# Group normalisation in three runs about a pivot, with the K tiles ahead of the Q tiles

### What does this kernel compute?

```python
xg = x.reshape(B, 32, C // 32, L)                      # C = 512, L = 1024
xn = ((xg - mean(xg)) * rsqrt(var(xg) + 1e-5)).reshape(B, C, L) * gn_w + gn_b
q, k, v = split(w_qkv @ xn + b_qkv)                    # 8 heads of 64 channels
weight = softmax(q.T @ k / 8, over the queries)
h = w_proj @ (v @ weight.T) + b_proj
x = x + h
...
```

### What was edited?

- The group statistics go in three runs: chunk 0, chunk 1, and chunks 2 and 3. The mean of the channels' means of the first 512 positions is the pivot of a group; it is made as soon as these statistics are there. Deviations are taken about it. The products of variances, of deviations and of squared deviations follow each other without a step of VectorE between their results; the variance is the mean of the squares less the square of the mean deviation.
- `gmat` is loaded between chunk 0 and chunk 1 of x and has a semaphore of its own.
- ScalarE, GpSimd and VectorE normalise chunk 0 ahead of chunk 1; GpSimd makes the low part of chunk 0's second half, which VectorE made before. VectorE makes both low parts of chunk 1 behind the shift of chunks 2 and 3. The first copy of V weights on ScalarE comes behind the normalisation of chunks 2 and 3.
- The prologue on TensorE begins with the K tiles of chunks 0 and 1; the Q tiles follow. It ends with two passes of the second Q tile and two of the second K tile.

The hunks left out rename small tiles, add the semaphore, and raise one wait of the load queue from 1 to 2.

```diff
--- before
+++ after
@@ -177,16 +177,16 @@
 SPLIT_MEANS = 3
 LAST_PARTS = (slice(0, HALF // 2), slice(HALF // 2, HALF))
 
-EARLY_WARM_UP = (10, 4)
-WARM_UP_BESIDE_STATISTICS = (2, 3, 2, 2)
-WARM_UP = (3, 9)
+RUNS = ((0,), (1,), (2, 3))
+AGGREGATED, DEVIATED, SPREAD, SQUARED, VARIED, CENTRE, SCALED, SHIFTED = range(1, 9)
+GN_STEPS = SHIFTED
 
 
 SCALED_BY_ACT = (1, 2, 3, 7)
 SCALED_BY_DVE = (4, 6, 5)
 XN_HI_ORDER = (0, 1, 2, 3, 4, 6, 5, 7)
-XN_LO_DVE = (1, 2, 3, 4, 6, 5, 7)
-GN_STEPS = 9
+XN_LO_POOL = (0, 1)
+XN_LO_DVE = (2, 3, 4, 6, 5, 7)
 
 
 def program(nc, x, w_qk, w_v, w_proj, b_v0, vectors0, group_mean,
...
@@ -309,6 +309,7 @@
         tile_ps = [fill_ps[0][:, :], fill_ps[1][:, :], pv_ps[:, 0:HALF], pv_ps[:, HALF:L]]
         main_ps = [fill_ps[0][:, :], fill_ps[1][:, :], s_ps[0][:, 0:HALF], s_ps[0][:, HALF:L]]
         rows_ps = s_ps[1][:, 0:HALF]
+        pivot_ps, dev_ps, spread_ps = s_ps[0][:, 0:CH], s_ps[1][:, 0:CH], s_ps[1][:, HALF:HALF + CH]
 
         last_ps = [main_ps[MAIN_BANK["Y", 7]][:, 0:HALF // 2], rows_ps[:, 0:HALF // 2]]
         var_ps = s_ps[1][:, HALF:HALF + 16].rearrange("p (j n) -> p j n", n=4)
...
@@ -389,9 +391,9 @@
 
         @block.sync
         def _(sp):
-            for i in range(2):
-                sp.dma_start(x_in[:, i, :], x[i, :, :]).then_inc(x_loaded[i], 16)
-            sp.dma_start(gmat[:, :], group_mean).then_inc(const_loaded, 16)
+            sp.dma_start(x_in[:, 0, :], x[0, :, :]).then_inc(x_loaded[0], 16)
+            sp.dma_start(gmat[:, :], group_mean).then_inc(gmat_loaded, 16)
+            sp.dma_start(x_in[:, 1, :], x[1, :, :]).then_inc(x_loaded[1], 16)
             sp.dma_start(bias0[:, :, :], vectors0).then_inc(const_loaded, 16)
             sp.dma_start(raw_qk[:, 0, 1, :, :], w_qk[0, 1, :, :, :]).then_inc(k0_loaded, 16)
             for i in range(2, CH):
...
@@ -467,8 +469,8 @@
                     if t in PROLOGUE:
                         n = 2 * c + half
                         pe.wait_ge(xn_hi, XN_HI_ORDER.index(n) + 1)
-                        if 2 in passes and n == 0:
-                            pe.wait_ge(xn_lo_pool, 1)
+                        if 2 in passes and n in XN_LO_POOL:
+                            pe.wait_ge(xn_lo_pool, XN_LO_POOL.index(n) + 1)
                         elif 2 in passes:
                             pe.wait_ge(xn_lo, XN_LO_DVE.index(n) + 1)
 
@@ -600,71 +602,74 @@
 
             def warm_up(count):
                 for _ in range(count):
-                    pe.matmul(pv_ps[:, HALF:HALF + P], warm[:, :], warm[:, :], start=True, stop=True)
-
-            def group_tile(g, column, values):
-
-                pe.wait_ge(gn_chain, GN_STEPS * g + (1, 5)[column])
-                pe.matmul(s_ps[column][:, 2 * g:2 * g + 2], gmat[:, :], values, start=True, stop=True).then_inc(gn_tile, 1)
-
-            def group_means(g):
-                group_tile(g, 0, mv[:, 2 * g:2 * g + 2, 0])
-
-            def group_spreads(g):
-                group_tile(g, 1, spread[:, 2 * g:2 * g + 2])
-
-            three, last = PROLOGUE[:3], PROLOGUE[3]
-
-            def prologue(tiles, c, n):
-                for t in tiles:
-                    fill_tile(t, [c], (n,))
-
+                    pe.matmul(s_ps[0][:, HALF:HALF + P], warm[:, :], warm[:, :], start=True, stop=True)
+
+            def group_pivot(r):
+
+                at = slice(RUNS[r][0], RUNS[r][-1] + 1)
+                pe.wait_ge(gmat_loaded, 16)
+                pe.wait_ge(stats_done, 2 * RUNS[r][-1] + 1)
+                pe.matmul(pivot_ps[:, at], gmat[:, :], st[:, at, 0, 1], start=True, stop=True).then_inc(gn_tile, 1)
+
+            def group_moments(r):
+
+                at = slice(RUNS[r][0], RUNS[r][-1] + 1)
+                pe.wait_ge(gn_chain, r * GN_STEPS + AGGREGATED)
+                pe.matmul(spread_ps[:, at], gmat[:, :], mv[:, at, 1], start=True, stop=False)
+                pe.wait_ge(gn_chain, r * GN_STEPS + DEVIATED)
+                pe.matmul(dev_ps[:, at], gmat[:, :], neg_dev[:, at], start=True, stop=True).then_inc(gn_tile, 1)
+                pe.wait_ge(gn_chain, r * GN_STEPS + SPREAD)
+                pe.matmul(spread_ps[:, at], gmat[:, :], dev2[:, at], start=False, stop=True).then_inc(gn_tile, 1)
+
+            def prologue(tiles, c, *passes):
+                for n in passes:
+                    for t in tiles:
+                        fill_tile(t, [c], (n,))
+
+            k_first, q_first, q_second, k_second = PROLOGUE
             pe.wait_ge(warm_set, 1)
-            warm_up(EARLY_WARM_UP[0])
+            warm_up(10)
             pe.wait_ge(x_loaded[0], 16)
-            warm_up(EARLY_WARM_UP[1])
-            for n in range(2):
-                pe.wait_ge(stats_done, n + 1)
-                warm_up(WARM_UP_BESIDE_STATISTICS[n])
+            warm_up(4)
+            group_pivot(0)
+            warm_up(3)
+            group_moments(0)
+            warm_up(5)
             pe.wait_ge(x_loaded[1], 16)
-            warm_up(WARM_UP_BESIDE_STATISTICS[2])
-            pe.wait_ge(stats_done, 3)
-            warm_up(WARM_UP_BESIDE_STATISTICS[3])
-            pe.wait_ge(const_loaded, 32)
-            group_means(0)
-            warm_up(WARM_UP[0])
-            group_spreads(0)
-            warm_up(WARM_UP[1])
-
+            warm_up(4)
+            group_pivot(1)
+            warm_up(5)
+            group_moments(1)
+            warm_up(5)
+            prologue([k_first], 0, 0)
+            warm_up(3)
+            prologue([k_second], 0, 0)
+            warm_up(5)
+            prologue([k_first, k_second], 0, 1)
+            prologue([k_first], 1, 0, 1)
+            prologue([k_second], 1, 0, 1)
+            prologue([k_first], 0, 2)
+            group_pivot(2)
+            warm_up(4)
+            prologue([k_second], 0, 2)
+            group_moments(2)
             for c in range(2):
-                for t in (three[0], last):
-                    for n in range(2):
-                        prologue([t], c, n)
-            group_means(1)
-            prologue(three[:1], 0, 2)
+                prologue([q_first, q_second], c, 0)
             for c in range(2):
-                prologue(three[1:2], c, 0)
-            group_spreads(1)
-            for c in range(2):
-                prologue(three[2:], c, 0)
-            for c in range(2):
-                prologue(three[1:], c, 1)
-            early, late = three[:2], [three[2], last]
-            prologue(early[1:], 0, 2)
-            prologue(late, 0, 2)
-            prologue(early, 1, 2)
-            prologue(late, 1, 2)
-            for n in range(2):
-                prologue(early, 2, n)
-            for n in range(2):
-                prologue(early, 3, n)
-            for t in early:
+                prologue([q_first, q_second], c, 1)
+            prologue([q_first, q_second], 0, 2)
+            prologue([k_first, q_first], 1, 2)
+            prologue([k_second, q_second], 1, 2)
+            for c in range(2, CH):
+                prologue([k_first, q_first], c, 0, 1)
+            for c in range(2, CH):
+                prologue([q_second], c, 0, 1)
+            for t in (k_first, q_first):
                 for c in range(2, CH):
                     prologue([t], c, 2)
-            for t in late:
-                for c in range(2, CH):
-                    for n in range(2):
-                        prologue([t], c, n)
+            for c in range(2, CH):
+                prologue([k_second], c, 0, 1)
+            for t in (q_second, k_second):
                 for c in range(2, CH):
                     prologue([t], c, 2)
 
@@ -971,18 +976,22 @@
             def xn_whole(n):
                 normalised(n // 2, xn_scaled[:, n // 2, cols(n % 2)], n % 2).then_inc(x_scaled_act, 1)
 
+            act.wait_ge(gn_chain, SHIFTED)
+            xn_high(0)
             qk_weight_high(0, 1)
-            act.wait_ge(gn_chain, GN_STEPS)
-            for n in range(4):
-                xn_high(n)
+            xn_high(1)
+            act.wait_ge(gn_chain, GN_STEPS + SHIFTED)
+            xn_high(2)
+            xn_high(3)
+            xn_whole(1)
+            xn_whole(2)
             qk_weight_high(0, 0)
-            for n in range(1, 4):
-                xn_whole(n)
-            wv_high(0, 1)
-            act.wait_ge(gn_chain, 2 * GN_STEPS)
+            xn_whole(3)
+            act.wait_ge(gn_chain, 2 * GN_STEPS + SHIFTED)
             for n in XN_HI_ORDER[4:]:
                 xn_high(n)
             xn_whole(7)
+            wv_high(0, 1)
             act.wait_ge(const_made, 2)
             for t in PROLOGUE[:3]:
                 qk_tile(t)
@@ -1228,43 +1237,58 @@
             nc.vector.memset(warm[:, :], 0.0).then_inc(warm_set, 1)
             nc.vector.memset(neg_half[:, :], -0.5).then_inc(const_made, 1)
             nc.vector.memset(nf4_zero[:, :], 0.0).then_inc(nf4_zero_set, 1)
-            def statistics(i):
+            def statistics(i, halves=(0, 1)):
                 dve.wait_ge(x_loaded[i], 16)
```

(138 more changed lines are left out.)

### What did one profiled run look like?

The page is one execution under the profiler, slowest core; times in us unless marked ns, Lnnn a source line. Parts: engine busy times, 40 slices in busy tenths (PEclk is TensorE's granted clock), DMA queues, the critical chain, the costliest instruction groups (busy, mean ns, idle before and its releaser), DMA issues.

```text
span 346.1 us, 5674 instructions; the slowest of 8 cores (344.9 to 346.1 us)
## 1 busy us (share of the span) xinstructions
PE 339.3 (98%) x1982; PEld 236.9 (68%) x1982; DVE 264.6 (76%) x431; ACT 179.2 (52%) x427; POOL 168.3 (49%) x294
## 2 busy tenths in 40 slices
PE   7999999999999999999999999999999999999996
PEld 7777676675555556555355477788888778888785
DVE  2796656878888878677898499879985375489896
ACT  1586466445777768767787835513362232225110
POOL 0325153856877667676446424866091500056520
PEclk9999999999999999999999999999999999999999
DMA  7977000000016000000710015000021000000024
GB/s 178 270 223 244 2 1 2 1 2 0 2 29 217 0 0 3 1 2 0 242 62 2 1 56 188 0 2 0 0 81 44 1 2 0 0 2 0 0 91 153
DMA packets 5787, 18.21 MB, mean 53 GB/s; under 512 B 1024, under 2 KB 1536, under 8 KB 4864
## 3 DMA queue, kind: packets, MB, share of 16 engines
q1 hardware_dynamic: 5760, 17.86, 16.0%
HBM read 15.76 MB, written 2.10 MB: 52 GB/s over the span
## 4 chain that ended last, share of the span: by engine, by line
PE 88%; DVE 3%; ACT 3%; issue 2%; DMA 2%; POOL 1%; SPq 0%; POOLq 0%; DVEq 0%; ACTq 0%
PE fill L451 21%; PE scores L451 19%; PE scores L539 12%; PE pv_ps L552 8%; PE fill L552 8%; PE pv_ps L517 6%; PE pv_ps L451 6%; DMA x_in<-in_x 2%; ACT probs L999 2%; PE fill L517 2%; PE pv_ps L769 1%; DVE neg_max L1173 1%; PE scores L729 1%; PE scores L720 1%; ACT wv L966 0%
## 5 line engine op out<-in xcount | busy, mean ns | idle before, releaser
L999 ACT ACTIVATE probs<-scores,neg_max 128x512 f32<-128x512 f32 x128 | 86.4, 686 | 54.2 <-DVE neg_max L1176 41.0
L1176 DVE TENSOR_REDUCE neg_max<-scores 128x2 f32<-128x1024 f32 x48 | 57.4, 1216 | 15.9 <-PE scores L539 15.6
L539 PE MATMUL scores<-qq,kk 64*128 64x512 f32 x384 | 53.0, 403 | 0.4 <-ACT probs L999 0.2
L539 PEld LDWEIGHTS scores<-qq,kk 64*128 64x128 f32 x384 | 34.3, 184 | 22.7 <-issue 11.8
L1684 POOL TENSOR_TENSOR max_shift<-joint_max,neg_max 128x4 f32<-128x4 f32 x32 | 14.1, 439 | 39.0 <-DVE joint_max L1183 38.8
L552 PE MATMUL pv_ps<-probs,vs 128*64 128x512 f32 x128 | 30.0, 601 | 0.1
L552 PE MATMUL fill<-probs,vs 128*64 128x512 f32 x128 | 29.8, 600 | 0.3 <-POOL vs L1710 0.2
L1780 POOL TENSOR_TENSOR total<-tok 128x512 f32<-128x512 f32 x4 | 6.1, 1520 | 41.9 <-DVE tok L1562 32.1
L1173 DVE TENSOR_REDUCE neg_max<-scores 128x1 f32<-128x512 f32 x32 | 19.9, 684 | 8.4 <-PE scores L539 8.4
L1710 POOL TENSOR_TENSOR vs<-v_sb,factor 128x128 f32<-128x128 f32 x64 | 24.6, 405 | 2.5
L999 ACT ACTIVATION_READ_ACCUMULATOR probs<-scores,neg_max 128x1 f32 x128 | 25.8, 201 | 0.0
(11 more groups left out here) (217 smaller groups left out, 698.5 us busy)
## 6 DMA issues: line engine op xcount, KB each, us to landing
x_in<-in_x SPq DMA_DIRECT2D x4, 512.0 KB, 7.8
raw_qk<-in_w_qk SPq DMA_DIRECT2D x8, 256.0 KB, 14.2
wkv_raw<-in_w_kv SPq DMA_DIRECT2D x1, 2048.0 KB, 9.2
x_res<-in_x SPq DMA_DIRECT2D x4, 512.0 KB, 7.3
out<-tok SPq DMA_DIRECT2D x7, 256.0 KB, 2.2
raw_v<-in_w_v SPq DMA_DIRECT2D x1, 1024.0 KB, 13.5
raw_p<-in_w_proj SPq DMA_DIRECT2D x1, 1024.0 KB, 7.0
nf_q<-in_qidx SPq DMA_DIRECT2D x1, 1024.0 KB, 9.1
```

What stands on the lines that cost most here:

```text
L539: mm = pe.matmul(s_ps[half][:, cols(h)], kk[rows, pair % 2, a, s * P:(s + 1) * P], qq[rows, pair % 2, m, cols(half)], start=(n == 0), stop ...
L999: nc.scalar.activation(probs[at][:, h, cols(half)], s_ps[half][:, cols(h)], ACT.Exp, bias=neg_max[:, at, half, h:h + 1], accum_out=row_sum ...
L1176: nc.vector.tensor_reduce(neg_max[:, k % DEEP, half, :], s_ps[half][:, :].rearrange("p (h n) -> p h n", h=2), AX_X, ALU.max, negate=True). ...
```

### How fast was the old version?

| | before |
|---|---|
| median of 3 executions | 347.44 us (347.37 to 347.82) |
| the profiled execution's own time | 348.15 us |
| its span (slowest core) | 346.1 us |
| span of the 8 cores | 344.9 to 346.1 us |
| granted TensorE clock of the cores | 0.998 to 1.0 |
| TensorE busy | 339.3 us (98%) |
| VectorE busy | 264.6 us (76%) |
| ScalarE busy | 179.2 us (52%) |
| GpSimd busy | 168.3 us (49%) |
| x chunk 0, chunk 1 landed | 5.67 us, 8.37 us |
| shift of chunks 0 and 1 started | 12.71 us |
| first prologue matmul | 13.86 us |
| shift of chunks 2 and 3 started | 19.45 us |
| first scores | 26.43 us |
| first V tile's products | 28.02 us |

### Did it help?

The kernel now needs 1.3% more time.

The changed kernel takes 352.13 us as the median of 4 executions, against 347.40 us before: the ratio is 1.013, with a 95% interval of 1.0113 to 1.0146. It is slower by about 4.7 us. One of its executions took 400 us with one half of the chip disturbed and is left out of the ratio; the other three took 352.11 to 352.15 us. The profiled executions themselves took 348.15 us before and 352.11 us after, so 4.0 us of the difference can be looked for in the two traces.

What follows compares the result with a forecast made beforehand. It took TensorE, busy 98% of the span, as the bound. Prologue +0.3, evictions +0.4 and V weights +0.3 made +1.0 us, taken as +0.8 with some absorbed: 348.2 us, range 347.0 to 349.3.

Steps and rivals of the forecast that it cites:

- The new chain for chunk 1 saves a trip, its shift comes at about 13.0 us instead of 12.87: Chunk 1's statistics chain: about 0.5 us saved, against later data and statistics split by chunk 0; shift about 13.0, before 12.87.
- Chunk 0 gets its shift near 9.7 us, so the first eight products end about 1.6 us earlier: Start of the prologue: chunk 0's early shift, near 9.7 us, lets the first eight products end at 15.1 us.
- The lead that the prediction let be lost again: Prologue: the 1.6 us lead goes as 16 products wait for Q's weights (16.7 us), then chunk 1's low parts.
- strongest way to the other side: Chain of chunks 2 and 3 runs 1 us earlier, 1.6 us lead reaches the scores, end at 346.3 us; faster 0.13.
- The shift of chunks 2 and 3 stays bound by its own statistics, 19.4 against 19.6: VectorE's chain for chunks 2 and 3: their own statistics set the shift, done at 19.4 us against 19.6.
- The low parts of chunk 1 come behind that shift, then 26 products of 0.227: Rest of the prologue: two low parts of 0.65 us after 19.4 reach 20.7, then 26 products end it at 26.7.
- The forecast of +0.3 for the prologue's end: End of the 48 prologue products: 26.7 us against 26.4 before.
- The second Q tile ends too late, its evictions hold the first scores by 0.4 us: Prologue's end: Q tile done two products before the end, not six; two 0.7 us evictions delay second half of first scores.
- The V weights follow late: another 0.2 to 0.5: V weights copied at 27.1 instead of 25.8, low parts end near 31.5; TensorE wants the last near 31.1: 0.2 to 0.5.
- Its data lands about 0.3 us later behind the group matrix: Load of chunk 1: the 64 KB group matrix ahead of it delays its landing by about 0.3 us.
- taken off as absorbed: Final sum: part of the +1.0 us was expected to be absorbed, leaving +0.8.

### Why the prediction missed the size

The main cause of the measured outcome, the largest of several: TensorE runs in program order, and products of zeros (there to keep its clock up) were placed between the pivot (the group mean about which deviations are taken) and the moments (the group's variance and deviation) of each of the three runs of statistics, and ahead of the first pivot, while the new chain has to pass TensorE at these very places. With these zero products cut from 16 to 7 and nothing else changed, the shift of chunks 2 and 3 started at 19.44 us instead of 20.74 as a mean of the cores, and the kernel took 350.27 us instead of 352.13 (ratio to the kernel before 1.0074 instead of 1.0130). With the old order of the last products alone it took 351.20 us. With fewer zero products, the old end order and one low part of chunk 1 put back ahead of the shift, it took 348.91 us (1.0041), so these three together hold about two thirds of the loss. In the timed runs the zero products are worth about 1.9 of the 4.7 us: the main cause, but less than half of the whole.

Counted at the first values (the first products with the softmax of unit 0), as a mean of the cores in the profiled executions, the loss is 3.52 us. Nine zero products fewer gave back 1.30, and the old order at the end 0.71. The kernel with all three undone came 1.28 us ahead of the one with fewer zero products alone, which leaves 0.57 for the low part. So 0.94 remains. Of it 0.70 is already there at the start of chunk 1's statistics, and it has two halves: chunk 1 landed at 7.91 us instead of 7.56, behind the group matrix, and on three cores VectorE was still in chunk 0's chain when it landed (start at 8.28 as a mean). The kernel before with the new load order alone had the later landing too (7.86) and took 0.6 us more. Most of the rest, 0.18 us, lies between the shift of chunks 2 and 3 and the first scores (7.19 us against 7.01).

Point by point, with the prediction's steps in short:

- The direction and the place were right: TensorE bounds the kernel, nothing later absorbs a delay, and what is lost before the first values is still lost at the end (+3.52 there, +3.43 at VectorE's last instruction).
- "The new chain for chunk 1 saves a trip, its shift comes at about 13.0 us instead of 12.87" is the step that failed first. It priced a trip to TensorE at the 0.5 us of the kernel before and left out what stands in TensorE's queue at that time. The diff shows it: `warm_up(5)` between pivot and moments, at 0.24 us each, is 1.2 us. VectorE waited 1.01 us for the moments of chunk 1 where it had waited 0.40. Measured on the slowest core, the shift started at 13.84; mean of the cores +1.54 us instead of +0.1. The statistics of chunk 1 also started 1.06 us later: 0.51 because it landed later (forecast 0.3), and the rest because on six of eight cores VectorE was still in chunk 0's chain. That the statistics are cut in two was foreseen, and costs 0.49 us (1.10 us between the two starts, against 0.61).
- "Chunk 0 gets its shift near 9.7 us, so the first eight products end about 1.6 us earlier" was right in the shift (9.56 as a mean) and wrong in what follows from it. The eighth product ended at 16.9 us as a mean against 15.9: 1.0 later. In TensorE's queue the first product stands behind the moments of chunk 1 and five zero products, so it began no earlier than before (13.05 us against 13.09), and eight more zero products stand between the first three. The lead that the prediction let be lost again never came about, and so its strongest way to the other side had nothing to build on.
- "The shift of chunks 2 and 3 stays bound by its own statistics, 19.4 against 19.6" failed in the same way: +2.06 us as a mean. VectorE waited 0.66 us for the moments behind four zero products and a product of the second K tile.
- "The low parts of chunk 1 come behind that shift, then 26 products of 0.227" was right in kind. The shift to the first scores grew by 0.87 us, from 7.01 to 7.88 (forecast 0.5, from 6.8 to 7.3), and the low part put back ahead gave 0.59 of it back. (The sum's own terms give 26.6, not 26.7.) The forecast of +0.3 for the prologue's end failed through the late shift that it started from: the first scores came 2.93 us later.
- "The second Q tile ends too late, its evictions hold the first scores by 0.4 us" was right: the scores took 1.98 us to the first V tile instead of 1.59, and 1.59 again with the old end order. "The V weights follow late: another 0.2 to 0.5" was right at its lower end: 0.20 us (10.50 us from the first V tile to the first values, against 10.30). On the slowest core the weight load for the first V tile waited 0.3 us for GpSimd's low part of the V weights; before, it had no such wait.
- "Its data lands about 0.3 us later behind the group matrix" agrees with the trace of the kernel before with that load order alone (0.30 us as a mean); in the changed kernel it was 0.51. The timed runs put that load order at 0.6 us.
- The forecast of 348.2 us is 3.9 us short: 2.3 us by the chain (+2.06 where it had -0.2), 0.4 by the rest of the prologue (+0.87 where it had +0.5), 0.2 taken off as absorbed where nothing was, 0.4 behind the first values (+4.0 in the profiled times against +3.52 there, all of it behind VectorE's last instruction), and 0.7 by what the timed medians show beyond the two traces (4.7 against 4.0 us: the profiled execution of the kernel before was 0.7 us over its median); the scores and the V weights together cost 0.1 less than forecast.

The rival that seemed natural, that the split into three runs costs VectorE too much, did not carry that step: with two runs and the zero products kept, chunk 1's shift came only 0.27 us earlier (13.21 against 13.48). That kernel took 354.38 us; on its slowest core TensorE idled 2.3 us ahead of the first product and its granted clock was then 0.50. So it doesn't tell what two runs would take with fewer zero products, and that rival stays open for a tuned kernel.

### What carries over to other kernels?

Filler work that keeps a clock up is work in an in-order queue: count every filler product that stands ahead of a product which a latency chain waits for, and give it only the time in which the chain is away on other engines. When a chain gets new stages or a new order, the filler has to be measured out again; here none at all (353.0 us) and the full number (352.1 us) both took more time than seven of the sixteen (350.3 us). And an order of products is judged at its end too: the tile that the next stage reads after two evictions has to finish that much earlier than the last one.

### What did the runs show of the hardware?

- The granted clock fell behind gaps that look small. Without the zero products ahead of the group products, TensorE on one core had waits of 0.81 and 0.39 us with one-column products between them, and the clock was 0.54 in the stretch from 8 to 10 us and 0.61 from 10 to 12. Two other cores of the same execution were busy for 1.28 and 1.29 us of the 2 us from 8 to 10: the first went to 0.77 and then 0.50 in the next two stretches, the second stayed at 1.00. So in one execution much the same activity was followed by half a clock on one core and by a full clock on another.
- The Trainium skill, page "TensorE: Matmul & The Clock Gate", section "What's actually happening", states that a gate passes the array's clock at 1.2 or 2.4 GHz by how busy TensorE has been. The granted clock of 0.50 in the kernel with two runs of statistics is the lower of the two, and five zero products took 2.33 us there against 1.28 at full clock; the trace agrees.
- Moving a 64 KB load between two loads of 512 KB moved both: the first landed 0.60 us earlier and the second 0.30 us later, as means of the 8 cores in one execution of each kernel. The six other kernels with that load order agree in kind: the first 0.46 to 0.59 us earlier, the second 0.35 to 0.54 later. A load of 10 KB, issued at about 2.1 us behind them, was waited for until 9.8 us on one core.
